# A state-space mixer with routed experts: the first expert's transposes moved to the third tile's head, and the decay products of odd tiles behind a convolution block

**Profile.** How to read it: one execution, slowest core, us unless ns; L and a number is a source line. 1 busy time by engine, 2 the same in 40 slices (tenths; PEclk the granted TensorE clock), 3 DMA queues, 4 the chain that set the end, 5 groups by cost and what they waited for, 6 DMA issues and landing times. The chain is left out here.

```text
span 446.2 us, 7146 instructions
## 1 busy us (share of the span) xinstructions
PE 380.4 (85%) x2296; PEld 312.1 (70%) x2296; DVE 306.1 (69%) x616; ACT 191.1 (43%) x474; POOL 227.1 (51%) x284
## 2 busy tenths in 40 slices
PE   0885965774999999988999999998999999999453
PEld 0653643634878797957788968877788899999442
DVE  5736956766849385969757467879764667584696
ACT  1335865162272634363363553453455332533511
POOL 3200178875354190744655561907382655937980
PEclk9999889785999999999999999999999999999786
DMA  8960025582344756734664545754675656967934
GB/s 280 309 154 0 13 107 177 165 302 76 109 142 145 240 182 210 252 107 165 200 192 173 183 176 182 224 154 150 219 230 204 193 201 196 317 194 260 255 119 142
DMA packets 56469, 81.40 MB, mean 182 GB/s; under 512 B 5136, under 2 KB 34832, under 8 KB 56304
## 3 DMA queue, kind: packets, MB, share of 16 engines
q1 hardware_dynamic: 54560, 75.82, 53.8%
q0 software_dynamic: 1872, 5.13, 3.1%
HBM read 64.37 MB, written 16.56 MB: 181 GB/s over the span
## 5 line engine op out<-in xcount | busy, mean ns | idle before, releaser
L1064 PEld LDWEIGHTS BANK<-ARENA 128*128 128x128 f32 x736 | 87.7, 197 | 19.3 <-ACT ARENA L900 7.1
L1064 PE MATMUL BANK<-ARENA 128*128 128x128 f32 x736 | 89.0, 281 | 12.5 <-ACT ARENA L900 6.8
L633 POOL TENSOR_TENSOR ARENA<-ARENA 128x512 f32<-128x512 f32 x64 | 83.0, 1308 | 3.8
L1197 DVE SCALAR_TENSOR_TENSOR ARENA<-BANK,CONVC,ARENA 128x511 f32<-128x511 f32 (+2 forms) x72 | 53.7, 748 | 38.5 <-ACT ARENA L749 21.4
L706 POOL DMA_INDIRECT gate_rows<-ARENA x23 | 22.8, 989 | 108.4 <-DVE ARENA L1313 60.4
L966 PE MATMUL BANK<-ARENA,W_MAIN 128*128 128x512 f32 x160 | 74.7, 613 | 0.0
L1018 PE MATMUL BANK<-ARENA 128*128 128x128 f32 x384 | 50.1, 289 | 10.5 <-POOL ARENA L633 9.9
L1018 PEld LDWEIGHTS BANK<-ARENA 128*128 128x128 f32 x384 | 48.7, 203 | 12.8 <-issue 9.1
L966 PEld LDWEIGHTS BANK<-ARENA,W_MAIN 128*128 128x128 f32 x160 | 31.0, 200 | 34.9 <-issue 34.9
L1119 DVE TENSOR_TENSOR ARENA<-ARENA,BANK 128x256 f32<-128x256 f32 (+1 forms) x110 | 49.4, 449 | 6.8 <-POOL ARENA L674 2.9
L1119 DVE TENSOR_TENSOR BANK<-BANK,ARENA 128x512 f32<-128x512 f32 x62 | 42.9, 693 | 3.8 <-ACT ARENA L913 3.8
(11 more groups left out here) (126 smaller groups left out, 621.1 us busy)
## 6 DMA issues: line engine op xcount, KB each, us to landing
ARENA<-source_rows SPq DMA_DIRECT2D x96, 144.0 KB, 3.3
ARENA<-in_w_gate SPq DMA_DIRECT2D x23, 512.0 KB, 3.9
ARENA<-in_w_up SPq DMA_DIRECT2D x23, 512.0 KB, 4.8
ARENA<-in_w_down SPq DMA_DIRECT2D x23, 512.0 KB, 5.8
source_rows<-ARENA SPq DMA_DIRECT2D x16, 288.0 KB, 3.9
ARENA<-in_x SPq DMA_DIRECT2D x8, 512.0 KB, 6.1
ARENA<-x_by_expert SPq DMA_DIRECT2D x23, 129.0 KB, 5.5
ARENA<-gate_rows SPq DMA_DIRECT2D x4, 512.0 KB, 8.7
```

Of the source, the lines that this page charges most:

```text
L633: nc.gpsimd.tensor_tensor(out=rows, in0=E2[par][:, slot, :].unsqueeze(1).to_broadcast([P, HD, HEADS]), in1=rows, op=ALU.mult).then_inc(x_s ...
L1064: ins = nc.tensor.matmul(bank[:, f * P:(f + 1) * P], lhsT=WEXP[:, slot, at:at + P], rhs=FXT[par][:, j, :], start=(j == 0), stop=(j == DK - 1))
L1197: ins = nc.vector.scalar_tensor_tensor(out=acc[:, off:], in0=bank[:, 0:GW - off], scalar=CONVC[:, blk, j:j + 1], in1=acc[:, off:], op0=ALU ...
```

**Timings so far.**

| what | value |
| --- | --- |
| time, median of 3 runs | 450.09 us (449.55 to 450.25) |
| the profiled execution's own time, its span | 448.01 us, 446.2 us |
| TensorE, matmul | 380.4 us busy, 85% |
| three convolution blocks on TensorE, from 193.06 us on | 5.31 us |
| VectorE | 306.1 us, 69% |
| ScalarE | 191.1 us, 43% |
| GpSimd | 227.1 us, 51% |
| granted clock of TensorE, mean | 0.951 |
| granted clock in the tenth of 40 equal slices (about 100 to 112 us) | 5 tenths of full speed |

**Task.**

```python
x = L0_attn_hidden_states                    # (2, 1024, 256)
xn = _layernorm(x)
# mixer
proj = xn @ in_proj_w.T                      # gate 512 | x, B, C 768 | dt 64
xBC = silu(conv_b + causal 4-tap convolution of proj's middle part)
dt = softplus(dt + dt_bias); A = -exp(A_log)
y = _ssd(x * dt, dt * A, B, C) + D * x       # 64 heads of 8, state of 128, decays exp(cumsum(dt * A))
hg = y * silu(gate)
s = (hg * rsqrt(mean(hg * hg) + EPS) * norm_w) @ out_proj_w.T
# experts
e = argmax(sigmoid(xn @ router_w))
f = ((silu(xn @ gate_w[e]) * (xn @ up_w[e])) @ down_w[e]) * max_prob
out = x + s * silu(f)
```

**Modification.** The transposes and the copy of the first expert unit (tx of unit 0) leave the expert's own steps and stand right behind the head of the third tile, in stage 1. In odd stages pair moves from behind the head to behind the first convolution block of the stage, where there is one. Nothing else changes place.

```diff
 def expert_unit(k):
 
-    steps = [("tx", 0, 0)] * (k == 0)
+    steps = []
     if k > 1:
         steps.append(("fy", k - 2, 0))
...
     steps = []
+    pair = [("pair", t + 1, 0)] * (u % 2) * ahead
     if ahead:
-        steps += [("head", t + 1, 0)] + [("pair", t + 1, 0)] * (u % 2)
-    steps += conv[:-1] * early + [("norm", t - 1, 0)] * (u > 0) + conv[-1:] * early
+        steps += [("head", t + 1, 0)]
+    if t == 1:
+        steps.append(("tx", 0, 0))
+    steps += conv[:1] * early + pair + conv[1:-1] * early + [("norm", t - 1, 0)] * (u > 0) + conv[-1:] * early
```

**After the run.** Faster: a run takes 2.4% less time than it did.

The changed kernel took 438.67 us (median of 5 runs, 438.33 to 441.54), the kernel before 449.55 us (5 runs, 447.63 to 450.25). The ratio is 0.9762, 95% interval 0.9726 to 0.9798: faster by 10.9 us. The profiled execution of the changed kernel took 441.54 us, the slowest of its five, with a span of 439.7 us against 446.2 us before.

The account below looks back on a forecast made before the run. Where the change acts, the other engines were taken to hold up TensorE, with VectorE setting what arrives: 450.1 - 7.5 - 0.7 = 441.9 us. Predicted 442 us, 8 times in 10 between 438.5 and 446.

Parts of the forecast that it names:

- the large term: Second tile's stage: VectorE arrives at the tile's own products about 7.5 us earlier, through shorter waits for tanh and exponentials.
- the small term: Another odd stage: a convolution block runs inside TensorE's 1.98 us wait for the head's copy; 0 to 1.8 us, counted 0.7.
- The way to the other side: Seven odd stages: decay factors about 0.8 us later, VectorE waits each time; ends near 454 us; chance of slower 0.05.

**Why the prediction was right, and where it was off.**

The forecast was 442 us, 7.5 us from the stage of the second tile and 0.7 us from the other odd stages; measured were 438.67 us, from 449.55 us. The direction, the mechanism and the size of the large term held, the small term was sized too low. The measured time lies at the lower end of the forecast's range (438.5 to 446 us): the gain was 3 us larger than its sum, and that it still fell inside is in part luck.

The main cause is that in the second tile's stage VectorE waits much less for work that stands late in ScalarE's queue: 2.65 us instead of 4.03 + 4.08 us. From the first tile's state copy to the first scaling of the second tile's products VectorE took 24.52 us before and 18.24 us after. Both moves have a share: with the transposes and the copy moved alone the stretch took 20.44 us and the kernel 443.4 us; with the decay products moved alone it took 21.44 us and the kernel 443.26 us; with both in this stage only it took 16.69 us and the kernel 441.22 us. Which share is the larger is not shown: with the same order in this stage, two executions took 18.24 and 16.69 us, and the gains of the single moves by time (6.5 and 6.6 us, each with an interval of 2.5 us or more either way) add up to more than the 10.9 us of both.

- That the first expert's copy, of 0.37 us, stands in ScalarE's queue behind the tanh of the last convolution block: right. After the change it runs at 94.37 us instead of 106.08 us, and the first expert's products start without a wait where TensorE had idled 6.82 us. The Trainium skill, page "TensorE: Matmul & The Clock Gate", section "Architectural detail: the array is 16× 32×32, not 1× 128×128", says that ScalarE's queue is strictly first in, first out; this trace agrees, with 0.37 us of work held by a tanh that itself waited 2.52 us.
- That the first expert's products took 6.42 us behind the gap and 3.73 us later on: right, and it is the clock. From 102 to 112 us the granted clock was 0.50 of full speed before, the lower of the two levels (1.2 GHz), and 1.00 after. With TensorE kept busy through the gap in the old order, the products took 3.84 us, and VectorE's two waits for the expert fell from 5.28 to 2.70 us.
- That VectorE arrives about 7.5 us earlier at the second tile's own products: 6.28 us in the profiled execution of the changed kernel and 7.83 us in the one with both moves in this stage only. The forecast that the first taps come earlier by about their 4.03 us of waiting, and that part of this goes back behind the second block's copy, held: they come 4.4 us earlier after the state copy (2.48 instead of 6.91 us), and a wait of 2.65 us stands before the second block's taps.
- The mis-sized term is what the decay products' move gives in the later odd stages: counted with 0.7 us, it brought 2.4 us. The forecast put TensorE's wait in the sixth stage at 0 to 1.8 us; the wait fell from 1.98 to 0.27 us and the trace gained 1.49 us there, so the range held and the value taken from it was too low. It also said that TensorE has nothing to fill elsewhere. In the tenth stage TensorE indeed has no wait at its decay products, but VectorE's first taps waited there behind the exponentials: this wait of 4.01 us became 0.60 + 2.44 us, a wait of 0.55 us of TensorE for VectorE went, and the trace gained 0.87 us. With the decay products put back in these later stages alone (441.22 us) the wait of 4.01 us returned and both steps were absent.
- That TensorE is dense after this stage, so that the shift stays: nearly right. Where TensorE had run further ahead than VectorE it gave 0.9 us back within two tiles, and near the end it lost more and regained part (a lead of 8.7 us at the fourteenth tile, 8.1 us at the end, counted from the first tile's last product).
- The way to the other side, later decay factors that make VectorE wait for them or for the second block in seven odd stages: the waits before the second block came, 2.65, 2.40 and 2.44 us in the second, sixth and tenth stage, but each is shorter than the wait before the first taps that it replaced (4.03, 4.09 and 4.01 us). Only five of the seven odd stages with decay products have a convolution block in front, so the change moves them in five.

What stays open: stage by stage the traces add up to 6.3 + 2.4 = 8.7 us, and the timed difference is 10.9 us with an interval of about 1.6 us either way, so some 2 us have no stage. The profiled execution of the changed kernel was the slowest of its five, and how the others spent their time was not seen. Their mean granted clock was recorded: 0.951 to 0.964 in the five runs of the changed kernel against 0.937 to 0.952 in sixteen runs of the kernel before, while the two profiled executions have 0.952 and 0.951. So a part of the 2 us may be the clock; that is not shown.

**What to carry to other kernels.**

Look for short work without late inputs that stands behind a long wait in an in-order queue: here a copy of 0.37 us held TensorE for 6.82 us. To size a move, follow the engine that sets the next step through the whole stage, and count its waits, not only those of the engine whose row was moved. A gap on TensorE can cost more behind it, in products at the lower clock: here about half of the 5.28 us that VectorE waited (2.58 us went when only the gap was filled with other products).

**What the runs showed of the hardware that was not expected.**

The clock differs between executions at the same place of the program. While the rows were ranked, far ahead of any change, the granted clock from 43 to 54 us was 0.84 in two of six profiled executions, 0.74 in one and 0.50 in three; 32 records of ranking products took 5.18 us in the kernel before and 6.83 us in the changed one. The Trainium skill, page "TensorE: Matmul & The Clock Gate", Part 1, says that the point at which the clock rises in sustained matmul work varies from run to run, by half a microsecond either way. Here it varies by more: in work that began at 43.3 to 44.3 us, the clock rose between 46 and 48 us in two of the six executions, between 48 and 50 in one and between 54 and 58 in three. In the sixth stage the same wait of 1.98 us was followed by convolution products of 5.31 us in the kernel before (clock 1.00 from 190 to 198 us) and of 7.01 us in the run with the gap filled by other products (0.79). A few microseconds between two single executions therefore need not be the change's; the steps between stages of two aligned traces say more.
